# Two graph layers on one core: the second layer's gate product as seven block products instead of a dense one

## The chip, the core and the metric

The kernel runs on one core of a Trainium2 chip. The core has a matrix engine (TensorE; PE in the profile, its weight loads PEld), VectorE (DVE), ScalarE (ACT), GpSimd (POOL) and SyncE (SP), whose queue issues all DMAs of this kernel, 16 DMA engines, an on-chip memory (SBUF) and the accumulators behind the matrix engine (PSUM: 8 banks of 128 x 512 floats). The metric is the device time of one execution in microseconds.

## The reference

x has 128 graphs of 64 nodes and 768 features, adj says which nodes are joined. Two layers follow each other, each on the rectified layer norm of x and added to x.

```
h = relu(layernorm(x))                                    # layer 0: 6 heads of 128
x = x + softmax(q k^T / sqrt(128) masked by adj) v Wf + bf    # q, k, v = h Wq + bq, ...
s = relu(layernorm(x))                                    # layer 1: 12 heads of 64
h = s W ;  logits = leaky(w_src . tanh(h) + w_dst . tanh(h)^T), masked by adj
f = elu(softmax(logits) h + b)
gate = sigmoid(s H_w^T + H_b)
x = x + gate * f + (1 - gate) * s
```

All matrix products but the attention's are 768 x 768. s is called the state below, s H_w^T the gate product.

## The kernel before

*Tiling.* Four graphs make a group of 2 x 128 rows (two row tiles t = 0, 1), so there are 32 groups (GROUPS). Operands are split into a high and a low half in 16 bits, and a product is three matrix products (high x high, high x low, low x high). The rows of a group are brought to the engine's order by DMA transposes on SP (`transpose_rows` and `transpose_blocks`, L597 and L603).

*Steps.* Step i (`one(i, ...)` of each engine, called by `steps`, L546) works on layer 0 of group i, on the first part of layer 1 of group j = i - 1, and on the end of layer 1 of group p = i - 2. Steps 3 to 30 are one loop body; 0, 1, 2 and 31 to 33 are written out with what they lack or have more. Each engine's instructions stand in the order of its own `one`, and engines wait for each other by semaphores, so an instruction that waits holds up all behind it on its engine.

*PE in a steady step:* first query product of group i, with output block products 4 to 6 of group j between its parts; second query product; attention of p, tile 0; first key product; attention of p, tile 1; second key product; value product 0; scores; value product 1; layer 1's products for tiles 0 and 1 (`project_h`); gate product for tile 0 (`project_gate`, L910); contexts of layer 0; gate product for tile 1 with the operands of the logits (`logit_operands`, L923) after its first third; logits (L939); output block products 0 to 3 of group i. A dense product of a row tile (`project_rows`, L757) is 18 matmuls of 512 columns and 18 of 256.

*Output blocks.* The output product (Wf) of groups 2 to 30 is already done as seven block products (`form_product`, L1007): rows tile x feature half and weights cut in 2 x 2 blocks of 384 x 384; sums of blocks on both sides make seven products do for eight. Each is nine matmuls of 384 columns. The seven "forms" of the weights (four blocks, of which one is not used, and four sums T1 to T4) were stored in HBM in the first steps, and each group loads them again into four slots that take the place of Wf in SBUF (`slot`, L216; `next_forms`, L634; `late_forms`, L644): six forms, 12 DMAs of 288 KB a group, T2 stays. The other side's sums are made by VectorE (`whole_sums`, L1476; `low_sums`) and ScalarE (`high_sums`), and VectorE adds each product to x (`add_form`, L1506).

*VectorE in the stretch that the change touches:* biases of the queries, the low half of the state (`low_part`, L1265: whole - high, 768 wide, two tiles), the first output's division (`output_first`, L1317), bias of the first keys (L1272), output gating for tile 0 (`output_elu`, `output_gated`), second output, bias of the second keys, moments of the next x, gating for tile 1, `low_values` (L1406), scores and softmax of layer 0, in it the low half of the next group's state (again `low_part`). Later: low half of layer 1's values, source and target terms as reductions of GpSimd's products (L1456, L1461), their split into three parts (L1550 to L1556), the gate argument for tile 0 (L1540: PSUM x scale + bias), low context, sums of contexts, spread of the target terms over the heads (L1563), gate argument for tile 1, then output blocks and masking.

*GpSimd:* addition of the kept state (L2315), bias of the output (L2310), products of tanh with the source and target rows (L2343, L2344), bias of the output product (L2386). *ScalarE:* normalised rows, high half and whole (L1897), the kept state once more (L1938), exponentials, tanh, evictions.

*SP in a steady step:* transposes of layer 1's probabilities; of the state's high and low half; loads of the next rows and of three forms; two stores of y; two moves of x; transposes of layer 0's probabilities (4) and of the next group's state (4); three more forms; probabilities again.

## Time and profile before

| | |
|---|---|
| median of 3 runs | 2475.27 us (2474.31 to 2479.05) |
| profiled execution | 2474.52 us, span 2472.7 us |
| granted TensorE clock | 0.996 |
| busy share of the span | PE 98%, DVE 80%, ACT 42%, POOL 31% |
| DMA | 52.1% of 16 engines' time, 141 GB/s |

The span runs from the first to the last instruction. Busy is the time in which an engine executes; matmuls are pipelined, so a row's duration is longer than the distance to the next row. The chain of waits is followed back from the last instruction to what released each piece. In a timeline a row gives start, duration, engine, line, operation, and in brackets the idle time before it with what ended it. DMA rows give the time from issue to landing.

### The profile page before, as it was taken

Reading aid. Unit: us, or ns where it says so; the run is one execution under the profiler, and the core shown is the slowest. Engines: PE = TensorE matmul, PEld = TensorE weight load, DVE = VectorE, ACT = ScalarE, POOL = GpSimd, SP = SyncE. Lnnn points to the kernel's source line nnn. Section 1 sums busy time; section 2 is a strip of 40 time slices with the busy share of each in tenths; the row PEclk is TensorE's granted clock in tenths of the full one; section 3 lists DMA queues with packets and bytes.
Section 4 is the critical chain, followed back from the end, with each engine's and each line's share of the span. In section 5 each row is a group of like instructions: output and inputs, shape, how many; then the busy total and the mean of one; then the engine's idle time right before and its main releaser. Section 6 shows DMA issues by size and latency. Waiting matters only on the chain.

```text
span 2472.7 us, 56637 instructions
## 1 busy us (share of the span) xinstructions
PE 2433.9 (98%) x22660; PEld 1744.9 (71%) x22691; DVE 1966.4 (80%) x2978; ACT 1045.5 (42%) x1356; POOL 764.5 (31%) x531
## 2 busy tenths in 40 slices
PE   8899999999999999999999999999999999999997
PEld 6666777766777767777767777667777667777675
DVE  7877788787788787787887787877887877877867
ACT  6434443444443444343444443444434444434444
POOL 0223323233313233323233222333232333232341
PEclk9999999999999999999999999999999999999999
DMA  7365655545555445555445555455555555554552
GB/s 263 92 146 151 145 148 144 126 144 146 151 149 140 124 145 136 159 146 151 116 145 140 154 146 135 132 150 143 147 142 128 144 146 151 150 140 124 143 120 53
DMA packets 607738, 349.47 MB, mean 141 GB/s; under 512 B 516305, under 2 KB 533201, under 8 KB 607697
## 3 DMA queue, kind: packets, MB, share of 16 engines
q1 hardware_dynamic: 607696, 348.88, 52.1%
q8 instruction: 31, 0.51, 0.1%
q14 instruction: 11, 0.08, 0.0%
HBM read 172.60 MB, written 29.88 MB: 82 GB/s over the span
## 4 chain that ended last, share of the span: by engine, by line
PE 91%; DVE 4%; ACT 1%; issue 1%; DMA 1%; SPq 1%; POOL 0%; DVEq 0%; POOLq 0%
PE pair_prj L762 43%; PE pair_prj L788 14%; PE pair_att L788 14%; PE pair_prj L1044 12%; PE pair_att L806 3%; PE pair_att L889 2%; PE pair_att L905 1%; DVE w_lo L1222 1%; PE pair_att L951 1%; SPq L600 0%; SPq L606 0%; ACT w_hi L1893 0%; DMA arena<-in_L_gnn_Wq 0%; DMA arena<-arena 0%; DVE w_top L1184 0%
## 5 line engine op out<-in xcount | busy, mean ns | idle before, releaser
L762 PE MATMUL pair_prj<-w_hi,arena 128*128 128x512 f16 (+1 forms) x4776 | 1121.2, 325 | 3.5 <-DVE arena L1472 2.1
L762 PE MATMUL pair_prj<-w_lo,arena 128*128 128x512 f16 (+1 forms) x2388 | 776.8, 325 | 0.0
L762 PEld LDWEIGHTS pair_prj<-w_hi,arena 128*128 128x128 f16 x4776 | 467.4, 98 | 309.5 <-issue 3.6
L788 PE MATMUL pair_prj<-arena,w_hi 128*128 128x256 f16 x2376 | 394.2, 273 | 2.6 <-DVE arena L1272 2.2
L788 PE MATMUL pair_att<-arena,w_hi 128*128 128x256 f16 x2160 | 360.0, 273 | 0.0
L762 PEld LDWEIGHTS pair_prj<-w_lo,arena 128*128 128x128 f16 x2388 | 233.9, 98 | 148.2 <-issue 0.8
L788 PE MATMUL pair_prj<-arena,w_lo 128*128 128x256 f16 x1188 | 324.7, 273 | 0.0
L2284 POOL TENSOR_TENSOR rstd<-var_eps,minus_half 128x2 f32<-128x2 f32 x62 | 87.2, 1406 | 748.0 <-DVE var_eps L1241 737.9
L788 PE MATMUL pair_att<-arena,w_lo 128*128 128x256 f16 x1080 | 294.4, 273 | 0.0
L1044 PE MATMUL pair_prj<-w_hi,arena 128*128 128x384 f16 x870 | 250.2, 326 | 0.0
L788 PEld LDWEIGHTS pair_prj<-arena,w_hi 128*128 128x128 f16 x2376 | 228.8, 98 | 29.5 <-DVE arena L1272 2.4
L2343 POOL TENSOR_TENSOR arena<-arena,src_row 128x768 f32<-128x768 f32 x62 | 111.7, 1801 | 418.2 <-ACT arena L2000 413.3
L788 PEld LDWEIGHTS pair_att<-arena,w_hi 128*128 128x128 f16 x2160 | 211.3, 98 | 36.9
L1897 ACT ACTIVATE h_hi<-arena,shift,rstd 128x768 f16<-128x768 f32 x124 | 120.6, 1019 | 189.0 <-DVE shift L1246 189.0
L1922 ACT ACTIVATE p_place<-p_place 128x768 f32<-128x768 f32 x62 | 52.3, 844 | 344.0 <-DVE p_place L1605 344.0
L2310 POOL TENSOR_TENSOR arena<-arena,b_row 128x768 f32<-128x768 f32 x60 | 108.5, 1808 | 220.8 <-DVE arena L1317 220.8
L2315 POOL TENSOR_TENSOR arena<-arena 128x768 f32<-128x768 f32 x60 | 108.8, 1813 | 152.6 <-ACT arena L1938 152.6
L1516 DVE SCALAR_TENSOR_TENSOR arena<-pair_prj,w_undo,arena 128x384 f32<-128x384 f32 x203 | 124.8, 615 | 33.3 <-PE pair_prj L1044 33.3
L1268 DVE TENSOR_TENSOR arena<-arena,h_hi 128x768 f16<-128x768 f32 x124 | 118.5, 987 | 38.4 <-ACT arena L1897 38.4
L2000 ACT ACTIVATE arena<-pair_prj,w_undo 128x768 f32<-128x768 f32 x62 | 55.8, 900 | 194.9 <-PE pair_prj L762 194.9
L2344 POOL TENSOR_TENSOR arena<-arena,dst_row 128x768 f32<-128x768 f32 x62 | 132.8, 2142 | 0.0
L1897 ACT ACTIVATE arena<-arena,shift,rstd 128x768 f32<-128x768 f32 x128 | 123.9, 1013 | 10.1 <-DVE shift L1673 5.0
(244 smaller groups left out, 3975.2 us busy)
## 6 DMA issues: line engine op xcount, KB each, us to landing
w_hi<-forms SPq DMA_DIRECT2D x179, 288.0 KB, 4.3
w_lo<-forms SPq DMA_DIRECT2D x179, 288.0 KB, 4.9
arena<-in_x SPq DMA_DIRECT2D x63, 768.0 KB, 4.3
out<-arena SPq DMA_DIRECT2D x64, 384.0 KB, 2.3
arena<-arena SPq DMA_DIRECT2D x31, 768.0 KB, 3.5
arena<-arena SPq DMA_TRANSPOSE x372, 3.2
arena<-in_L_gnn_Wq SPq DMA_DIRECT2D x2, 1152.0 KB, 9.5
arena<-in_L_gnn_Wk SPq DMA_DIRECT2D x2, 1152.0 KB, 10.6
```

Of the source, the lines that this page charges most:

```text
L762: mm = nc.tensor.matmul(pair[:, lo:hi], lhs(a, k), weight(m, k, b)[:, lo:hi], start=(k == 0 and n == 0), stop=(k == KT - 1 and n == 2))
L788: mm = nc.tensor.matmul(pair[:, c * 256:(c + 1) * 256], weight(m, k, a)[:, o:o + P], (ht0_hi, ht0_lo)[b][:, k, :], start=(k == 0 and n == ...
L806: mm = nc.tensor.matmul(place, pt[:, a, :], hv, start=(n == 0), stop=(n == 2))
L1044: mm = nc.tensor.matmul(place, terms[a][:, k, :], w, start=(opens and k == 0 and q == 0), stop=(k == 2 and q == 2), skip_group_check=not o ...
L1268: nc.vector.tensor_tensor(h_lo[:, t, :], rows[:, t, :], h_hi[:, t, :], ALU.subtract)\
L1516: nc.vector.scalar_tensor_tensor(x1[:, t, columns(half)], place, col(w_undo, WF), x1[:, t, columns(half)], ALU.mult, ALU.add).then_inc(x1_ ...
L1897: return nc.scalar.activation(dst[:, t, :], src[:, t, :], ACT.Relu, bias=shift[n][:, t:t + 1], scale=rstd[n][:, t:t + 1])
L2284: nc.gpsimd.tensor_tensor(rstd[n][:], var_eps[n][:], minus_half[:], ALU.pow).then_inc(rstd_ready[n], 1)
L2310: nc.gpsimd.tensor_tensor(o, o, b1_row[:].unsqueeze(1).broadcast_to([P, H1, E1]), ALU.add)\
L2315: nc.gpsimd.tensor_tensor(held(g)[:, t, :], held(g)[:, t, :], scratch(t, g)[2], ALU.add)\
L2343: nc.gpsimd.tensor_tensor(by_src, th, src_row[:], ALU.mult).then_inc(src_prod, 1)
L2344: nc.gpsimd.tensor_tensor(by_dst, th, dst_row[:], ALU.mult).then_inc(dst_prod, 1)
```

## The change

In groups 2 to 29 (`seven_gate`) the gate product too is cut in 2 x 2 blocks of 384 x 384 and done as seven block products (`gate_form`), from forms of the gate's weights. VectorE makes four sums of state blocks from the whole rows, ScalarE their high halves, VectorE their low halves, and SP transposes them (four more transposes a step). All seven forms of Wf and five of the gate's are loaded in each step, two of the gate's stay (`gate_unit`). ScalarE copies four partial results out of PSUM, VectorE adds three, GpSimd adds the gate's bias. The order on PE becomes: gate blocks 0 to 3, contexts, block 4, operands of the logits, blocks 5 and 6, logits, output blocks 0 to 3. The low half of the next group's state is made by GpSimd instead of VectorE. In step 2 the gate's weights are loaded whole, GpSimd makes their four sums, ScalarE and VectorE split them, and SP stores 16 half forms; the closing step loads Wf and the gate's weights back whole (16 DMAs instead of 8). Some semaphores are merged, with the same waits.

```diff
+        def seven_gate(g):
+
+            return not isinstance(g, int) or 2 <= g <= GROUPS - 3
...
+                def first_forms():
+                    sp.wait_ge(forms_stored, GATE_STORED)
+                    for n, form in ((1, B11), (2, B21), (3, T3), (0, T2)):
+                        load_form(n, form)
+
+                def gate_forms():
+                    for n, form in enumerate((B11, T3, T2, B21)):
+                        after_held(sp, transposes_held, f_psum, f_before(j) + 4 + n)
+                        load_form(n, FORMS + form)
+
+                def last_gate_form():
+                    after_held(sp, transposes_held, g_psum, g_before(j) + 1)
+                    load_form(0, FORMS + B22)
+
+                def output_forms():
+                    for n, form in ((1, B11), (2, B21), (3, T3)):
+                        after_held(sp, transposes_held, g_psum, g_before(j) + n + 1)
+                        load_form(n, form)
+                    after_held(sp, transposes_held, g_psum, g_before(j) + 7)
+                    load_form(0, T2)
 
                 def late_forms():
-                    for n, form in enumerate((T4, T1, B22)):
-                        after_held(sp, transposes_held, f_psum, f_before(i) + 1 + n)
-                        load_form(n, form, slot_landed[n])
+                    for n, form in ((1, T4), (2, T1), (3, B22)):
+                        after_held(sp, transposes_held, f_psum, f_before(i) + n)
+                        load_form(n, form)
...
+                def turn_sums(part):
+                    for pair in range(2):
+                        if part:
+                            after_held(sp, transposes_held, state_sums, 6 * (j - 2) + 5 + pair)
+                        else:
+                            after_held(sp, transposes_held, state_hi, 2 * (j - 2) + 1 + pair)
+                        sp.dma_start_transpose(turned_sums(pair, part), (state_high, state_low)[part][pair])\
+                            .then_inc(state_landed, DMA)
 
...
+                        after_held(sp, transposes_held, g_psum, g_before(j))
                     transpose_rows(1, 0, ht1_hi, j)
+                    if seven_gate(j):
+                        turn_sums(0)
                 if mid:
...
-                    next_forms()
+                if mid and seven_gate(j):
+                    turn_sums(1)
+                    gate_forms()
...
+                if mid and seven_gate(j):
+                    last_gate_form()
+                    output_forms()
...
+                def gate_form(n):
+
+                    s = j - 2
+                    if n == 0:
+                        pe.wait_ge(h_ready, 2 * j + 1)
+                    elif n == 1:
+                        pe.wait_ge(state_landed, 4 * DMA * (s + 1))
+                    elif n == 2:
+                        pe.wait_ge(gate_copied, 4 * s + 1)
+                    elif n == 3:
+                        pe.wait_ge(h_ready, 2 * j + 2)
+                    elif n == 4:
+                        pe.wait_ge(weight_loaded[WF][0], 5 * DMA)
+                        pe.wait_ge(gate_copied, 4 * s + 3)
+                    elif n == 6:
+                        pe.wait_ge(gate_summed, 3 * s + 2)
+                    if n < 4:
+                        pe.wait_ge(slot_landed[n], slot_filled(n, i, 1))
+                    elif n == 6:
+                        pe.wait_ge(slot_landed[0], slot_filled(0, i, 2))
+
+                    def state(part):
+                        ht = (ht1_hi, ht1_lo)[part]
+                        return (ht[:, 0:3, 0:P], turned_sum(3, part), turned_sum(2, part), ht[:, 3:6, 0:P],
...
+                if mid and seven_gate(j):
+                    gate_form(4)
+                    logit_operands()
+                    gate_form(5)
+                    gate_form(6)
+                    logits()
+                    form_product(i, 0)
+                    for n in range(1, 4):
+                        form_product(i, n)
                     return
...
+                def state_sums_made():
+
+                    s = 6 * (j - 2)
+                    first, second = [[rows[:, t, h * QUARTER:(h + 1) * QUARTER] for h in range(2)] for t in range(T)]
+                    dve.wait_ge(full_made[1], 2 * j + 2)
+                    dve.wait_ge(o_psum, 2 * p + 1)
+                    nc.vector.tensor_tensor(state_whole[1], second[0], second[1], ALU.add).then_inc(state_sums, 1)
+                    nc.vector.tensor_tensor(state_whole[3], first[0], second[0], ALU.subtract).then_inc(state_sums, 1)
+                    dve.wait_ge(state_sums, s + 1)
+                    nc.vector.tensor_tensor(state_whole[2], state_whole[1], first[0], ALU.subtract)\
+                        .then_inc(state_sums, 1)
+                    dve.wait_ge(state_sums, s + 3)
+                    nc.vector.tensor_tensor(state_whole[4], first[1], state_whole[2], ALU.subtract)\
+                        .then_inc(state_sums, 1)
+
+                def state_lows():
+
+                    for pair in range(2):
+                        dve.wait_ge(state_sums, 6 * (j - 2) + 4)
+                        dve.wait_ge(state_hi, 2 * (j - 2) + 1 + pair)
+                        nc.vector.tensor_tensor(state_low[pair], sums_place[:, pair * C:(pair + 1) * C],
+                                                state_high[pair], ALU.subtract).then_inc(state_sums, 1)
+
+                def add_gate(n):
+
+                    t, half = ((0, 0), (1, 1), (1, 0))[n]
+                    dve.wait_ge(g_psum, g_before(j) + 4 + n)
+                    dve.wait_ge(gate_copied, 4 * (j - 2) + 1 + n)
+                    nc.vector.scalar_tensor_tensor(gate[:, t, columns(half)], gate_place(3 + n), col(w_undo, WG),
+                                                   gate[:, t, columns(half)], ALU.mult, ALU.add)\
+                        .then_inc(gate_summed, 1)
...
+                if mid and seven_gate(j):
+                    state_sums_made()
...
+                if mid and seven_gate(j):
+                    state_lows()
...
@@ -1780,8 +2025,6 @@
                     shift0()
                     if nxt and not second:
                         low_values(1)
-                        low_part(0, 0, 2 * i + 1)
-                        low_part(0, 1, 2 * i + 2)
...
+                if mid and seven_gate(j):
+                    h_low(0)
+                    h_source(0)
+                    h_target(0)
+                    h_low(1)
+                    h_source(1)
+                    h_target(1)
+                    split_source_and_target()
+                    add_gate(0)
+                    context_low(0)
+                    add_gate(1)
+                    for n in (0, 2, 1, 3):
+                        whole_sums(n)
+                    spread_over_heads(0)
+                    spread_over_heads(1)
+                    add_gate(2)
+                    low_sums(2, 1)
+                    add_form(i, 0)
+                    low_sums(1, 2)
+                    last_context_low()
+                elif mid:
...
+                def high_state(pair):
+
+                    act.wait_ge(state_sums, 6 * (j - 2) + 4)
+                    act.wait_ge(p0_lo_made, j)
+                    nc.scalar.activation(state_high[pair], sums_place[:, pair * C:(pair + 1) * C], ACT.Copy)\
+                        .then_inc(state_hi, 1)
+
+                def copy_gate(n):
+
+                    t, half = ((0, 0), (1, 1), (1, 0), (0, 1))[n]
+                    form = (0, 1, 2, 6)[n]
+                    act.wait_ge(g_psum, g_before(j) + form + 1)
+                    if n == 0:
+                        act.wait_ge(y_ready, 2 * p + 2)
+                    nc.scalar.activation(gate[:, t, columns(half)], gate_place(form), ACT.Copy,
...
+                if last and seven_gate(j):
+                    h_from_kept(0, p)
+                    high_state(0)
+                    high_state(1)
+                    end_output_exp(0, p)
+                    output_parts(1, p)
...
+                if isinstance(i, int) and i == 2:
+                    high_gate_term(T1, 5)
+                    act.wait_ge(o_psum, 2)
+                    high_gate_term(T3, 6)
+                    high_gate_term(T2, 7)
+                    act.wait_ge(forms_stored, GATE_HIGH_STORED)
+                    act.wait_ge(weight_ready, made_ready(GATE_TERM, T1))
+                    high_gate_term(T4, 8)
...
+                def low_part(t):
+
+                    pool.wait_ge(full_made[0], 2 * i + t + 1)
+                    nc.gpsimd.tensor_tensor(h_lo[:, t, :], rows[:, t, :], h_hi[:, t, :], ALU.subtract)\
+                        .then_inc(lo_made[0], 1)
+
+                def sum_gate_term(form, left, right, done):
+                    pool.wait_ge(terms_summed, done)
+                    nc.gpsimd.tensor_tensor(gate_term_of[form], gate_term_of[left], gate_term_of[right], ALU.subtract)\
+                        .then_inc(terms_summed, 1)
+
+                def add_gate_bias(t):
+
+                    pool.wait_ge(gate_copied, 4 * (j - 2) + 4)
+                    pool.wait_ge(gate_summed, 3 * (j - 2) + (1, 3)[t])
...
                     add_h(0, p)
                     add_bias(0)
+                if third:
+                    pool.wait_ge(weight_loaded[WV][0], 2 * DMA)
+                    sum_gate_term(T1, T3, T1, 4)
+                    pool.wait_ge(weight_loaded[WV][1], 2 * DMA)
+                    sum_gate_term(T3, T2, T3, 5)
+                if last:
                     add_bias(1)
+                if third:
+                    sum_gate_term(T2, T2, T1, 6)
+                    sum_gate_term(T4, T4, T2, 7)
...
                         keep_copy()
+                    if nxt and not second:
+                        low_part(0)
...
+                    if seven_gate(j):
+                        add_gate_bias(0)
+                        add_gate_bias(1)
```

## Rows read from the trace of the kernel before

**Rows 1.** The page: the chain that ended last by engine; one group of VectorE.

```profile
PE 91%; DVE 4%; ACT 1%; issue 1%; DMA 1%; SPq 1%; POOL 0%; DVEq 0%; POOLq 0%
...
L1516 DVE SCALAR_TENSOR_TENSOR arena<-pair_prj,w_undo,arena 128x384 f32<-128x384 f32 x203 | 124.8, 615 | 33.3 <-PE pair_prj L1044 33.3
```

**Rows 2.** Chain of waits, a steady step: start us, duration us, what.

```profile
1177.02 1.55 PE pair_att L889 x48
1178.57 23.50 PE pair_prj L762 x144
1202.08 1.16 PE pair_att L905 x72
...
1209.36 0.05 issue
...
1210.01 5.85 PE pair_prj L1044 x36
...
1253.42 23.50 PE pair_prj L762 x144
```

**Rows 3.** Timeline of GpSimd, same step, idle time before in brackets.

```profile
1161.26 1.81 POOL L2315 TENSOR_TENSOR arena<-arena 128x768 f32<-128x768 f32 x1 [5.09 <-ACT arena L1938]
1163.02 1.80 POOL L2310 TENSOR_TENSOR arena<-arena,b_row 128x768 f32<-128x768 f32 x1
...
1191.39 1.80 POOL L2343 TENSOR_TENSOR arena<-arena,src_row 128x768 f32<-128x768 f32 x1 [13.61 <-ACT arena L2000]
1193.16 2.53 POOL L2344 TENSOR_TENSOR arena<-arena,dst_row 128x768 f32<-128x768 f32 x1
...
1200.95 1.80 POOL L2386 TENSOR_TENSOR arena<-arena,bf_row 128x768 f32<-128x768 f32 x1
```

**Rows 4.** Timeline of VectorE, ahead of the logits of the same step.

```profile
1202.07 0.73 DVE L1550 CAST parts_place<-src_dst 128x48 bf16<-128x48 f32 x1
...
1203.42 1.01 DVE L1540 SCALAR_TENSOR_TENSOR arena<-pair_prj,w_undo,bg_row 128x768 f32<-128x768 f32 x1
...
1207.27 1.81 DVE L1563 TENSOR_TENSOR arena<-pair_prj,of_head 128x768 bf16<-128x768 f32 x2
```

**Rows 5.** Timeline of SP's queue, the same step.

```profile
1201.18 2.56 SPq L600 DMA_TRANSPOSE arena<-arena  x2
```

**Rows 6.** DMA issues in 1211.5:1212.3, then in 1165.3:1168.9 (KB each, us to landing).

```profile
w_hi<-forms SPq DMA_DIRECT2D x1, 288.0 KB, 2.8
w_lo<-forms SPq DMA_DIRECT2D x1, 288.0 KB, 3.1
...
w_hi<-forms SPq DMA_DIRECT2D x3, 288.0 KB, 4.8
w_lo<-forms SPq DMA_DIRECT2D x3, 288.0 KB, 5.2
```

**Rows 7.** Timeline of ScalarE, the whole rows of the state.

```profile
1158.33 1.93 ACT L1897 ACTIVATE arena<-arena,shift,rstd 128x768 f32<-128x768 f32 x2
```

**Rows 8.** Timeline of VectorE, first half of the same step.

```profile
1159.38 1.88 DVE L1268 TENSOR_TENSOR arena<-arena,h_hi 128x768 f16<-128x768 f32 x2 [1.14 <-ACT arena L1897]
...
1161.51 1.14 DVE L1317 SCALAR_TENSOR_TENSOR arena<-pair_att,w_undo,rinv 128x384 f32<-128x384 f32 x2
...
1171.87 1.01 DVE L1272 SCALAR_TENSOR_TENSOR arena<-pair_prj,w_undo,bk_col 128x768 f32<-128x768 f32 x1
...
1179.57 0.95 DVE L1406 SCALAR_TENSOR_TENSOR p_place<-pair_prj,p_place 128x768 f16<-128x768 f32 x1
...
1192.78 1.23 DVE L1451 SCALAR_TENSOR_TENSOR arena<-p_place,arena 128x768 f16<-128x768 f32 x1 [2.56 <-ACT arena L2182]
```

**Rows 9.** Timeline of GpSimd and VectorE in step 2.

```profile
195.26 1.80 POOL L2310 TENSOR_TENSOR arena<-arena,b_row 128x768 f32<-128x768 f32 x1 [7.29 <-DVE arena L1317]
...
197.03 1.81 POOL L2315 TENSOR_TENSOR arena<-arena 128x768 f32<-128x768 f32 x1
...
203.22 0.95 DVE L1406 SCALAR_TENSOR_TENSOR p_place<-pair_prj,p_place 128x768 f16<-128x768 f32 x1
```

287 lines of the change are left out of this document (208 added, 79 removed).

## The prediction

> **What bounds the kernel now.** I read the page first: the matrix engine makes up 91% of the chain that ended last, so time is saved only where PE works less, and lost wherever it waits [rows 1]. The chain of waits of one steady step shows the pieces: the reader is to see that PE's pieces follow each other with one hole, 0.05 us, in front of the logits, and that the run of 144 matmuls returns after 1253.42 - 1178.57 = 74.85 us, the period of a step [rows 2]. Those 144 are four dense products of one size (second value product, the two products of the second layer, first gate product), so one costs 23.50 / 4 = 5.88 us. The four output block products take 5.85, so one block of nine 384-column matmuls costs 1.46 us. Last I read the timelines of GpSimd, VectorE, SP and ScalarE over the same step, for what lies just behind PE.
>
> **The change, part by part.**
>
> *PE work, 28 steps (groups 2 to 29).* Removed 2 x 5.88 = 11.75, added 7 x 1.46 = 10.24 us [rows 2]: **-1.5 us a step**, 42 us in all if nothing else binds.
>
> *What is late in front of the logits.* Let the second-layer products end at 1178.57 + 3 x 5.88 = 1196.2 as now. Four gate blocks end at 1202.05, the contexts (1.16) at 1203.2, the fifth block at 1204.7, the sixth, with the small operand products before it, at 1206.3; the seventh could end at 1207.8. Two things are not ready then. (a) VectorE. It cannot begin the source/target split sooner: it gets the second target product from GpSimd, whose next row starts at 1200.95 [rows 3], reduces it (some 0.95), and runs from the cast at 1202.07 to the end of the second head spread at 1207.27 + 1.81 = 1209.08 without a hole [rows 4]. The change takes one gate argument of 1.01 out of this stretch and puts in two 384-wide additions of 0.62 [rows 1, 4]: the spread ends at 1209.3. The logits need it. (b) The seventh block's weights. Their load stands on SP behind eight transposes, the last of which leave SP at 1201.18 + 2.56 = 1203.74 [rows 5]. On an idle queue a high half lands 2.8 us after issue and a low half 3.1 after its own issue 0.4 later, the pair after 3.5 [rows 6]: with 0.2 us between issues the weights are there at 1207.4, 1207.6 with more loads behind, and the block ends at 1209.1. So both logits are done at 1209.7 to 1209.9, against 1210.01 now [rows 2]: **+1.45 us a step** of new waiting. The loads that follow (three output forms, then the fourth when the seventh block is through) come one 288 KB half every 0.8 us, as the middle halves of six do (4.8 and, issued 0.4 later, 5.2) [rows 6]: the eighth half at 1213.2, the tenth at some 1214.4, about when the fourth output block starts. Bounds of (a) and (b) together: +1.25 (VectorE alone) to +2.5 (weights 1 us late).
>
> *VectorE earlier in the step.* Four 384-wide sums and two 768-wide low halves come in between the second query bias and the output gating; only later do two low halves of the next state leave. The sums need both full rows of the new state, which ScalarE ends at 1158.33 + 1.93 = 1160.26 [rows 7]; a 384-wide operation without a wait takes under 0.62, and two of the four wait for one before, so they would end at 1162.4. At 1161.26 GpSimd begins its addition of the kept state, 1.81 us [rows 3]. Do these two disturb each other? The rows say that they can: the target product that GpSimd starts at 1193.16 takes 2.53 instead of 1.80, and VectorE's operation beside it 1.23 instead of 0.95 [rows 3, 8]; the cast of 48 columns at 1202.07 takes 0.73 and ends just when GpSimd's addition of 1200.95 does (1202.75) [rows 3, 4]. So I let GpSimd come in between the third and the fourth sum: these end at 1164.05, the two low halves of the state (1.88) at 1165.9, the first output at 1167.3, where it now ends at 1161.51 + 1.14 = 1162.65 [rows 8]. GpSimd's bias starts then and not at 1163.02 [rows 3]: 4.3 us later. Behind it everything is a series (bias, ScalarE's exponential, gating, second output, second key bias), so the key bias ends at 1172.88 + 4.3 = 1177.2; the scores, which want it, start at 1177.02 now [rows 2, 8]: 0.2 us late. The next normalisation and gating, which again wait for GpSimd and ScalarE, follow; the low values end at some 1185.0 instead of 1180.5 [rows 8], while PE wants them after the second value product, 1184.45: in all **+0.7 us a step**. Without the disturbance all of this is 1.7 us earlier and the cost is 0. If the wait also passes on to the exponential, the clearing of the gaps and the tanh (ScalarE, one after the other), with GpSimd's moved low halves in the way of VectorE's subtraction, it is 1.6. It cannot be below 0: nothing leaves VectorE before this point. I take 0.7, since three rows show GpSimd and VectorE holding each other up for a whole instruction.
>
> The Trainium skill, page "SBUF — State Buffer", section "Who interferes with whom", says it as a rule: a VectorE instruction with two inputs in SBUF shares a port with a GpSimd instruction that reads SBUF, and whoever comes first keeps it for the whole instruction. The new sums and the moved low halves are of just that kind. By the rule the term stays at 0.7 or more, without it it is 0; the trace agrees with it in the 2.53 and the 1.23.
>
> *The low halves moved to GpSimd.* Two at some 1.8 us, in a stretch in which GpSimd idles for 13.61 us before the row at 1191.39 [rows 3]: nothing, if the products that follow start on time. They give VectorE back 1.9 us from 1186 on. ScalarE's new copies and gate evictions lie in its idle time before the context rows and behind, GpSimd's two bias additions and ScalarE's two tanh beside output products: nothing, and up to 0.5 if one of them stands in front of the logits' eviction.
>
> *SP.* Four more transposes (1.3 each) and six more pairs of loads (1.0 a pair). Early in the step SP runs some 5 us later, but its next wait is for the second store, and it is back in time for the block transposes: nothing; what is left is (b).
>
> *Once, in step 2.* The four sums of the gate's weights are made here: GpSimd gets four of 1152 elements (1.5 x 1.8 = 2.7 us each), in part before, in part behind its bias at 195.26; its last addition, now at 197.03, starts at 202.3 [rows 9]. VectorE's last gating and low halves of the sums (four, some 1.3 each) come behind that, and the low values, at 203.22 now [rows 9], at 210.8, whereas PE wants them at 209.2. The scores then wait until all forms are stored (213.7), which puts off the softmax by 10 us, the block transposes by 5 and the x rows further; the logits come 6 to 7 us later than now: **+6.5 us**, bounds +2 and +12. The closing step loads eight more quarters (6.4 us of transfer) well ahead of use: nothing.
>
> *Sum.* 28 x (-1.5 + 1.45 + 0.7) + 6.5 = 18 + 6.5 = +25 us. The profiled execution took 2474.5 (span 2472.7, and 1.8 around it), 0.75 below the median of the runs, 2475.3; on the median the forecast is **2500 us**.
>
> **The rivals.**
> *R1: the saving is eaten, and no more.* VectorE and GpSimd pass each other, the 0.7 is 0. For it: which of the two goes first between two sums hangs on some 0.05 us. Then 28 x (-0.05) + 6.5: 2480; from 2472 (no cost in step 2) to 2485.
> *R2: a good part is kept.* If GpSimd's product and the split come sooner, and the weights land sooner than an idle queue's 3.5 us, so that PE waits only some 0.6 us before the logits: 28 x (-0.9) + 6.5 = -19: 2456; all kept, 2440. Against it: VectorE's stretch from 1202.07 has no hole [rows 4].
> *R3: the delay feeds itself.* From the point at which low values, exponential and gaps push ScalarE's first tanh past the end of its product (some 1 us more than I forecast), the transposes, the weights' load and the logits all move with it: 28 x 1.6 + 6.5 = +51: 2526.
> *R4: the blocks don't run at 1.46.* Against it: the output blocks have the same shape and run at it [rows 2]. I give it nothing of its own.
>
> **How the numbers follow.** Forecast (2486 to 2513) 0.45; R1 0.25, R2 0.15, R3 0.15. About 0.2% (5 us) is what can be told from no change. Faster by more: R2 and a little of R1, 0.18; within: most of R1, 0.18; slower: the rest, 0.64. The range leaves out the far half of R2 and of R3: 2462 to 2528; the likeliest case's own is 2486 to 2513.
>
> **What would show it.** In the profile after: PE's share of the chain falls; the chain of one step has a wait before the logits (released by VectorE's spread or by the forms' landing) and smaller ones before the scores and the first product of the second layer (released by VectorE); GpSimd's addition of the kept state or VectorE's fourth sum is longer than 1.81 and 0.62; the gate blocks take 1.46 each; the first steps take some 6 us more. A period below 74.5 us with no wait before the logits would prove the main step wrong; a wait of 1.4 there but none before the scores, R1.

## The result

The changed kernel takes **2585.4 us** (2583.4 to 2589.6, four runs) against 2475.4 of the kernel before: 1.0444 times, 95% interval [1.0426, 1.0462]. Forecast were 2500 (2462 to 2528). The direction was right, the size was 110 us instead of 25.

Page of the changed kernel: engines with their busy share, then the chain that ended last ("issue" is time in which an engine waited for nothing that the profile shows).

```profile
PE 2436.8 (94%) x22408; PEld 1720.6 (67%) x22439; DVE 2158.4 (84%) x3120; ACT 1148.8 (44%) x1528; POOL 993.6 (38%) x649
...
issue 31%; DVE 24%; SPq 13%; ACT 12%; POOL 8%; PE 6%; DMA 6%; POOLq 0%; ACTq 0%; DVEq 0%
```

PE was 91% of the chain [rows 1] and is 6% of it now: the order of the work is set through VectorE, SP and GpSimd. Scores of steps 2, 3 and 31, kernel before (start us, duration us):

```profile
201.73 1.62 PE L889 MATMUL pair_att<-arena 128*64 128x64 f32 x48
...
277.76 1.62 PE L889 MATMUL pair_att<-arena 128*64 128x64 f32 x48
...
2374.60 1.62 PE L889 MATMUL pair_att<-arena 128*64 128x64 f32 x48
```

and the changed kernel:

```profile
201.82 1.62 PE L1027 MATMUL pair_att<-arena 128*64 128x64 f32 x48
...
294.23 1.62 PE L1027 MATMUL pair_att<-arena 128*64 128x64 f32 x48 [0.29 <-DVE arena L1466]
...
2481.84 1.62 PE L1027 MATMUL pair_att<-arena 128*64 128x64 f32 x48
```

Step 2 takes 92.4 instead of 76.0 (+16.4), the 28 steps from 3 on 2187.6 instead of 2096.8 (+90.8, 3.24 each); of the 109.0 by which the span grew, 1.8 lie elsewhere. What PE waits for in the changed kernel (us in total, times, longest):

```profile
PE pair_prj L1181 <- DMA w_lo<-forms: 63.0, 28, 3.2
PE pair_att L1027 <- DVE arena L1466: 25.7, 29, 2.3
...
PE pair_att L1094 <- issue: 3.1, 14, 0.2
```

Per step: 63.0 / 28 = 2.25 us before the seventh gate block (L1181) for its weights, (25.7 - 2.3) / 28 = 0.84 before the scores, 0.1 before the logits. And something that no row of before showed. Stretches of one step (from:to, length, busy time of PE, PEld, DVE, ACT and POOL, granted clock, DMA share, GB/s): the sixth block, the hole, the seventh block with the logits.

```profile
1261.50:1263.70 2.20, 2.20 (x17) 1.09 (x15) 2.20 (x5) 0.92 (x3) 1.85 (x2) 1.00 0.68 136
1263.70:1265.80 2.10, 0.09 (x1) 0.00 (x0) 2.06 (x5) 1.35 (x4) 0.00 (x0) 1.00 1.06 387
1265.80:1269.20 3.40, 3.14 (x12) 1.72 (x14) 2.39 (x4) 1.38 (x4) 0.21 (x1) 0.61 1.01 372
```

Behind the hole the granted clock is 0.61 for 3.4 us: mostly the lower level, 1.2 GHz. From the seventh block's start to the first query product PE needs 9.5 to 10.1 us in 16 of the 28 steps and 8.1 to 8.5 in the others, by their starts in the timeline; the mean of all is 9.04 and that of the others 8.23, so the low clock costs 9.04 - 8.23 = 0.8 us a step.

The hole itself, on PE:

```profile
1263.30 0.33 PE L1181 MATMUL pair_prj<-w_lo,arena 128*128 128x384 f16 x1
1263.47 0.33 PE L1181 MATMUL pair_prj<-w_hi,arena 128*128 128x384 f16 x1
1265.84 0.32 PE L1181 MATMUL pair_prj<-w_hi 128*128 128x384 f16 x1 [2.04 <-DMA w_lo<-forms]
```

A hole costs more than the idle time listed for it. The last row before it lasts 0.33 us, but without a wait the next would have started 0.16 to 0.17 after it, as that row does after the one above. From start to start it is 2.37 us here, so 2.2 are lost where 2.04 are listed: some 0.16 more for each hole.

Why the weights are late: SP's queue in that step, and the landing of the second half of the seventh block's weights (KB, us from its issue at 1262.32),

```profile
1250.74 5.36 SPq L671 DMA_TRANSPOSE arena<-arena  x4
1256.44 2.54 SPq L665 DMA_TRANSPOSE arena<-h_hi  x2
1259.09 2.56 SPq L665 DMA_TRANSPOSE arena<-arena  x2
1261.84 0.43 SPq L697 DMA_DIRECT2D w_hi<-forms  x1
...
w_lo<-forms SPq DMA_DIRECT2D x1, 288.0 KB, 3.4
```

The load goes out at 1261.84, 8.5 us after the first gate block's start (1253.34), where the forecast had some 7.7 [rows 5], and the second half lands 3.9 us later (1262.32 + 3.4), where it had 3.5 to 3.7 [rows 6]. ScalarE's probabilities, which the first transposes wait for, are late, because its exponential is. VectorE:

```profile
1218.02 2.16 DVE L1732 TENSOR_TENSOR arena<-arena 128x384 f32<-128x384 f32 x1
1220.21 0.56 DVE L1735 TENSOR_TENSOR arena<-arena 128x384 f32<-128x384 f32 x1
...
1243.70 2.36 DVE L1625 TENSOR_TENSOR p_place<-p_place,max 128x768 f32<-128x768 f32 x1
```

and GpSimd:

```profile
1217.94 1.82 POOL L2628 TENSOR_TENSOR arena<-arena 128x768 f32<-128x768 f32 x1 [5.09 <-ACT arena L2203]
...
1243.61 3.97 POOL L2662 TENSOR_TENSOR arena<-arena,h_hi 128x768 f16<-128x768 f32 x2 [4.85 <-ACT arena L2162]
```

and ScalarE's exponential:

```profile
1246.10 0.84 ACT L2476 ACTIVATE p_place<-p_place 128x768 f32<-128x768 f32 x1 [0.96 <-DVE p_place L1625]
```

The third state sum takes 2.16 us beside the kept state's addition (1.82, as in [rows 3]), its like without a neighbour 0.56; the softmax subtraction (some 0.96) takes 2.36 beside the moved low half, and the exponential waits for it.

Step 2 on PE: scores, then the second value product, then the contexts,

```profile
216.62 0.59 PE L900 MATMUL pair_prj<-w_hi,arena 128*128 128x512 f16 x1 [7.23 <-DVE p_place L1600]
...
240.34 2.10 PE L1043 MATMUL pair_att<-arena,p_place 64*128 64x64 f16 x72 [3.32 <-DMA arena<-arena]
```

and its clock behind the first of these holes:

```profile
216.60:221.60 5.00, 4.98 (x12) 1.74 (x13) 2.67 (x4) 2.88 (x4) 3.24 (x2) 0.50 0.89 298
```

7.2 + 3.3 us of holes; three dense products take 20.4 us instead of 17.6, the contexts 2.1 instead of 1.2, and the first 18 matmuls of the gate product behind them 3.9 (242.38 to 246.27) instead of 2.1, all in part at the lower clock: 5.4 us. With the holes that is 16.0 of the 16.4.

### The profile page after: what moved, and what is told of

The parts are those of the page before. It is cut to its first block, busy times and chain, and to the rows that moved or that the text cites. A ratio compares the mean times of both kernels' runs of the same rounds, so it can differ in the third digit from the quotient of the medians.

```text
span 2581.7 us, 58735 instructions
## 1 busy us (share of the span) xinstructions
PE 2436.8 (94%) x22408; PEld 1720.6 (67%) x22439; DVE 2158.4 (84%) x3120; ACT 1148.8 (44%) x1528; POOL 993.6 (38%) x649
## 4 chain that ended last, share of the span: by engine, by line
issue 31%; DVE 24%; SPq 13%; ACT 12%; POOL 8%; PE 6%; DMA 6%; POOLq 0%; ACTq 0%; DVEq 0%
SPq L671 6%; SPq L665 6%; DMA w_lo<-forms 4%; PE pair_prj L900 3%; DVE p_place L1625 3%; DVE arena L1535 2%; DVE bn_out L1422 2%; PE pair_prj L1181 2%; DVE arena L1543 2%; DVE arena L1532 2%; ACT arena L2162 2%; POOL arena L2623 2%; POOL arena L2674 2%; POOL arena L2628 2%; ACT arena L2444 2%
## 5 line engine op out<-in xcount | busy, mean ns | idle before, releaser
L900 PE MATMUL pair_prj<-w_hi,arena 128*128 128x256 f16 (+1 forms) x3432 | 809.9, 326 | 14.9 <-DVE p_place L1600 7.7
L900 PE MATMUL pair_prj<-w_lo,arena 128*128 128x256 f16 (+1 forms) x1716 | 559.7, 326 | 0.0
L900 PEld LDWEIGHTS pair_prj<-w_hi,arena 128*128 128x128 f16 x3432 | 336.9, 98 | 245.0 <-issue 23.3
L1227 PE MATMUL pair_prj<-w_hi,arena 128*128 128x384 f16 x870 | 255.0, 330 | 1.7 <-issue 0.9
L900 PEld LDWEIGHTS pair_prj<-w_lo,arena 128*128 128x128 f16 x1716 | 168.5, 98 | 108.9 <-issue 1.9
L1181 PE MATMUL pair_prj<-w_hi 128*128 128x384 f16 x336 | 114.2, 340 | 63.0 <-DMA w_lo<-forms 63.0
L2662 POOL TENSOR_TENSOR arena<-arena,h_hi 128x768 f16<-128x768 f32 x58 | 114.2, 1991 | 143.3 <-ACT arena L2162 143.3
L2674 POOL TENSOR_TENSOR arena<-arena,bg_row 128x768 f32<-128x768 f32 x56 | 100.3, 1812 | 156.8 <-ACT arena L2331 156.8
L1181 PE MATMUL pair_prj<-w_hi,arena 128*128 128x384 f16 x504 | 136.6, 326 | 0.0
```

The lines of the kernel that those rows point to most:

```text
L900: mm = nc.tensor.matmul(pair[:, lo:hi], lhs(a, k), weight(m, k, b)[:, lo:hi], start=(k == 0 and n == 0), stop=(k == KT - 1 and n == 2))
L1181: mm = nc.tensor.matmul(place, state(a)[:, k, :], form(b)[:, k * QUARTER:(k + 1) * QUARTER], start=(opens and k == 0 and q == 0), stop=(k ...
L1227: mm = nc.tensor.matmul(place, terms[a][:, k, :], w, start=(opens and k == 0 and q == 0), stop=(k == 2 and q == 2), skip_group_check=not o ...
L2662: nc.gpsimd.tensor_tensor(h_lo[:, t, :], rows[:, t, :], h_hi[:, t, :], ALU.subtract)\
L2674: nc.gpsimd.tensor_tensor(gate[:, t, :], gate[:, t, :], bg_row[:], ALU.add).then_inc(g_ready, 1)
```

## The experiments

Times are medians; each ratio is against the kernel before, run beside it. "Per step" is from scores to scores.

**1. The clock alone.** The kernel before with one wait.

```diff
+                    def operands_and_wait():
+                        logit_operands()
+                        if not isinstance(i, int):
+                            pe.wait_ge(logit_rhs_ready, 2 * j + 1)
-                    project_gate(1, between=logit_operands)
+                    project_gate(1, between=operands_and_wait)
```

> The kernel before, with one added wait: in steps 3 to 30 TensorE, after the first third of the gate product's second tile and the logits' operands, waits until VectorE has made the first head spread. From the rows of before that is a hole of about 2.7 us (first third and operands done at 1205.5, spread done at 1208.2). Theory: after a hole of 2 us and more the granted TensorE clock falls to 0.5 for some us, whatever is being loaded, and this costs another 1.6 us a step as in the changed kernel: 28 x 4.3 = +120 us, 2596 us, and the rest of the gate product shows a granted clock well below 1. Rival: the low clock of the changed kernel comes from its 288 KB loads, which run beside the seventh gate block; then the hole alone is paid, 28 x 2.7 = +76 us, 2551 us, and the clock stays 1.00.

Measured: 2578.1 us, 1.0418 [1.0401, 1.0436]. The hole is 2.8 us in every step (79.6 / 28), but steps of 79.2 and 77.8 us alternate. Two steps in a row, hole and what follows:

```profile
1250.10:1252.90 2.80, 0.03 (x1) 0.00 (x0) 2.77 (x6) 2.24 (x6) 0.00 (x0) 0.89 0.00 0
1252.90:1254.90 2.00, 1.98 (x5) 0.74 (x6) 1.76 (x3) 0.00 (x0) 0.00 (x0) 0.50 0.00 0
...
1329.30:1332.10 2.80, 0.01 (x1) 0.00 (x0) 2.77 (x6) 2.23 (x6) 0.00 (x0) 1.00 0.00 0
1332.10:1334.10 2.00, 1.98 (x10) 0.92 (x11) 1.76 (x3) 0.00 (x0) 0.00 (x0) 1.00 0.00 0
```

The same hole is followed once by clock 0.50 (5 matmuls in 2 us), once by 1.00 (10). Nothing is being loaded (DMA share 0.00), so the loads are not the cause, the hole is. The theory's size was too large: I had taken the low clock for a cost of every step (1.6); it is 79.2 - 77.8 = 1.4, in every second step. 28 x 2.8 + 14 x 1.4 = 98 us; of the 102.8 measured, the 0.16 that each hole costs beyond its idle time is nearly the rest. Why one step and not the next was not tried.

**2. Weights early.** SP's order in steps 3 to 30.

```diff
+                if moved:
+                    after_held(sp, transposes_held, v_psum, 2 * i + 2)
+                    transpose_rows(0, 0, ht0_hi, i + 1)
...
+                if moved:
+                    last_gate_form()
+                    transpose_rows(0, 1, ht0_lo, i + 1)
...
-                    last_gate_form()
                     output_forms()
```

> The changed kernel, only SP's order changed in steps 3 to 30: the high half of the next state is transposed before layer 0's probabilities, and the load of the seventh gate block's weights is issued between these and the transposes of the low half, some 5.5 us earlier. Theory (two things are late in front of the logits, the weights and, 1 us sooner, VectorE's spread): the seventh block follows the sixth without a hole, the hole moves in front of the logits (1265.2 to 1267.4 in the step that was read), the clock still falls: 0.9 us a step less, 2560 us. Rival (only the weights are late): hole and low clock go, 3.9 us a step less, 2476 us.

Measured: 2536.0 us, 1.0244 [1.0227, 1.0261]: 49 us less than the change, 1.7 a step. The wait on the forms is gone and another stands in its place, as the theory had it:

```profile
PE pair_att L1100 <- DVE arena L1807: 54.9, 57, 1.8
```

This hole is in two pieces (1.56 and 0.36 us, 1.92 in all), and the clock does not fall behind it (columns as above: the first piece, then the logits with the second):

```profile
1167.20:1168.70 1.50, 0.00 (x0) 0.11 (x2) 1.50 (x3) 1.48 (x4) 0.00 (x0) 1.00 1.05 399
1168.70:1169.70 1.00, 0.59 (x3) 0.20 (x3) 1.00 (x3) 0.63 (x1) 0.85 (x1) 1.00 0.99 323
```

From the logits to the first query product PE needs 6.8 us in all 28 steps. That part of the theory was wrong; the 0.8 us of the low clock came back. The rival (only the weights are late) is out.

**3. First output block ahead of the logits**, on top of 2.

```diff
                     gate_form(6)
-                    logits()
                     form_product(i, 0)
+                    logits()
```

> As the run with the early weights, and the first output block stands ahead of the logits on TensorE. Theory: the block (1.46 us) fills most of the hole in front of the logits, 0.7 us are left, and the clock stays at 1.00: 3.1 us a step less than the changed kernel, 2498 us. Rival (the clock falls because of the loads, not of the hole): only the hole's time comes back, some 1.5 us a step, 2543 us, and the stretch still shows a clock near 0.6.

Measured: 2534.7 us, 1.0241 [1.0224, 1.0258], the same as 2. The hole before the logits falls to 0.4 us, and PE waits elsewhere:

```profile
PE pair_att L1033 <- DVE arena L1472: 34.7, 29, 2.3
PE pair_prj L1233 <- DVE arena L1702: 16.0, 27, 0.6
PE pair_att L1100 <- DVE arena L1807: 10.0, 27, 0.8
```

Neither theory had that. VectorE's low sums (L1702) now meet GpSimd's gate bias. VectorE, then GpSimd:

```profile
1244.84 1.48 DVE L1702 SCALAR_TENSOR_TENSOR arena<-arena,h_hi 128x384 f16<-128x384 f32 x1
1246.24 0.60 DVE L1719 SCALAR_TENSOR_TENSOR arena<-pair_prj,w_undo,arena 128x384 f32<-128x384 f32 x1
1246.77 1.63 DVE L1702 SCALAR_TENSOR_TENSOR arena<-arena,h_hi 128x384 f16<-128x384 f32 x1
```

```profile
1244.10 3.89 POOL L2680 TENSOR_TENSOR arena<-arena,bg_row 128x768 f32<-128x768 f32 x2 [3.55 <-ACT arena L2337]
```

The low sums take three times as long beside it; L1719, which has one input in PSUM, takes 0.60 as ever. The Trainium skill, page "SBUF — State Buffer", section "Who interferes with whom", says that too: outside VectorE's two-port modes, an instruction of it with at most one input in SBUF does not contend with GpSimd. The trace agrees for L1719 (0.60, against 1.48 and 1.63 for the low sums, which have two). But one input in SBUF is not always safe: the 48-column cast, which has one, takes 0.73 us in each step beside GpSimd's addition [rows 3, 4] and 0.19 at 150.80 in the changed kernel, where GpSimd is idle.

**4. Gate bias later**, on top of 3.

```diff
                     if seven_gate(j):
+                        pool.wait_ge(sum_lo_made, 4 * (i - 2) + 2)
                         add_gate_bias(0)
```

> As the run with the first output block ahead of the logits, and GpSimd adds the gate's bias only when VectorE has made two of the low sums. Theory: with the hole before the logits filled, what is left is VectorE and GpSimd in each other's way: the low sums take 0.55 instead of 1.48 and 1.63, the third output block does not wait (0.60), VectorE reaches the next state 1 to 2 us sooner and the hole before the scores (1.19) closes in part: 1.2 to 1.8 us a step less than that run, 2492 us. Rival: the additions then hold up the masking as much, and only 0.6 us a step come back: 2518 us.

Measured: 2510.6 us, 1.0147 [1.0129, 1.0165]: 24 us less than 3, between theory and rival. The low sums take 0.55, the 0.60 us are gone; but the masking's first operation now takes 2.04 (0.94 in run 3):

```profile
1236.51 0.55 DVE L1702 SCALAR_TENSOR_TENSOR arena<-arena,h_hi 128x384 f16<-128x384 f32 x1
...
1238.96 2.04 DVE L1816 SCALAR_TENSOR_TENSOR p_place<-p_place 128x768 f32<-128x768 f32 x1
```

**5. State sums undisturbed.** The change, with one wait.

```diff
+                    if seven_gate(j):
+                        pool.wait_ge(lo_made[1], 2 * j + 2)
                     add_h(0, p)
```

> The changed kernel, with one wait more on GpSimd: in steps 3 to 30 its addition of the kept state for tile 0 starts only when VectorE has made the four state sums and the two low halves of the state. Theory: the third sum takes 0.55 instead of 2.16 us, the output gating and all behind it come some 1.0 us sooner, the hole before the scores (0.85 a step) goes, and as the softmax, tanh and block transposes come sooner too, the hole before the seventh gate block shrinks from 2.2 to 1.5: 1.5 to 2 us a step less, 2535 us. Rival: the addition then holds up another operation by as much, or the delay comes from the number of new operations alone: no change, 2585 us.

Measured: 2546.8 us, 1.0289 [1.0271, 1.0308]: 39 us less than the change. The third sum takes 0.55, the hole before the scores is gone, the one before the seventh block is not: 62.4 us in 28 times. PE came earlier by as much as the weights did. So the theory holds for the scores, not for what I had hung on them. The profiled execution took 2556.7 us, 10 more than the median; its steps 3 to 30 are 26.7 us shorter than the changed kernel's, about what the scores' hole cost. Where the other executions won their further 10 us is not shown.

**6. Softmax subtraction undisturbed.** The change, with one wait in GpSimd's `low_part`.

```diff
                     pool.wait_ge(full_made[0], 2 * i + t + 1)
+                    if not isinstance(i, int):
+                        pool.wait_ge(shifted0, i + 1)
```

> The changed kernel, with GpSimd's low halves of the next state waiting until VectorE's softmax subtraction is done (steps 3 to 30). Theory: the subtraction takes 0.96 us instead of 2.36, exponential, gaps and the first tanh come up to 0.7 us sooner, the probabilities and SP's block transposes too, the seventh block's weights land 0.7 us sooner, the hole is 1.5 us, and the clock falls in fewer steps: 1 to 1.7 us a step less, 2545 us. Rival: the low halves then hold up VectorE's product of the probabilities instead, and nothing is won: 2580 us or more.

Measured: 2556.4 us, 1.0320 [1.0304, 1.0336]: 29 us less. The subtraction takes 0.96 and the hole before the seventh block 50.8 / 28 = 1.8 instead of 2.25: the exponential's delay was part of the weights' delay, a smaller one than the 0.7 expected. The clock falls in 5 steps of 28 instead of 16, as the theory had it: 28 x 0.45 + 11 x 1.4 = 28 us.

**7. Low half back on VectorE**, in the change.

```diff
                         low_values(1)
+                        low_part(0, 0, 2 * i + 1)
+                        low_part(0, 1, 2 * i + 2)
...
-                        low_part(0)
-                        low_part(1)
                     products(0)
```

> The changed kernel with the low half of the next state back on VectorE, at its old place behind the second low values. Theory: GpSimd's low halves hold up VectorE's softmax subtraction (2.36 us for 0.96) and with it the exponential, the clearing of the gaps and ScalarE's first tanh; without them tanh starts at the end of its product, SP's block transposes and the seventh block's weights come about 0.8 us sooner, the hole is 1.4 us: 2563 us. Rival: the moved low halves were a relief for VectorE; back there they put off the normalisation and all behind it by up to 1.9 us, and the time is 2585 us or more.

Measured: 2629.8 us, 1.0630 [1.0608, 1.0652]: 44 us more, as the rival had it. A new hole stands in the gate product:

```profile
PE pair_prj L1181 <- DMA w_lo<-forms: 69.7, 28, 3.5
PE pair_prj L1181 <- DVE arena L1664: 35.8, 28, 1.3
```

L1664 is the low half of layer 1's values, queued behind the low halves on VectorE. So in the changed kernel the move was a relief against their old place on VectorE.

**8. The move alone**, in the kernel before.

```diff
                         low_values(1)
-                        low_part(0, 0, 2 * i + 1)
-                        low_part(0, 1, 2 * i + 2)
+                        if isinstance(i, int):
+                            low_part(0, 0, 2 * i + 1)
+                            low_part(0, 1, 2 * i + 2)
...
+                    if not isinstance(i, int):
+                        for t in range(T):
+                            pool.wait_ge(full_made[0], 2 * i + t + 1)
+                            nc.gpsimd.tensor_tensor(h_lo[:, t, :], rows[:, t, :], h_hi[:, t, :], ALU.subtract)\
+                                .then_inc(lo_made[0], 1)
                     products(0)
```

> The kernel before with one part of the change alone: in steps 3 to 30 the two low halves of the next state are made by GpSimd instead of VectorE. The prediction had this at nothing. Theory now: GpSimd's first low half holds up VectorE's softmax subtraction by 1.4 us, ScalarE's exponential and first tanh start some 0.7 us late, and a hole of that size opens before the logits, which had 0.05: 28 x 0.7, 2495 us. Rival (the forecast's nothing; VectorE is relieved by 1.9 us and makes up for it): 2475 us.

Measured: 2474.5 us, 0.9996 [0.9986, 1.0005]. The subtraction is held up here too, and nobody waits for it. VectorE, then ScalarE:

```profile
1257.38 2.36 DVE L1427 TENSOR_TENSOR p_place<-p_place,max 128x768 f32<-128x768 f32 x1
```

```profile
1265.05 0.90 ACT L2001 ACTIVATE arena<-pair_prj,w_undo 128x768 f32<-128x768 f32 x1 [2.83 <-PE pair_prj L762]
```

The first tanh had 2.83 us to spare. The forecast's "nothing" was right for the part by itself. In the changed kernel the exponential does wait for the subtraction (its row in the result); that the state sums, which stand ahead on VectorE, had used up the slack is argued from the order there, no run tests it alone.

**9. Step 2 with little to prepare.** GpSimd's four sums for 8 columns, VectorE's low halves cleared.

```diff
-                    nc.vector.scalar_tensor_tensor(gate_t_low[form], gate_term_of[form], col(w_scale, WG),
-                                                   gate_t_high[form], ALU.mult, ALU.subtract)\
+                    nc.vector.memset(gate_t_low[form], 0.0)\
...
-                    nc.gpsimd.tensor_tensor(gate_term_of[form], gate_term_of[left], gate_term_of[right], ALU.subtract)\
+                    nc.gpsimd.tensor_tensor(gate_term_of[form][:, :, 0:8], gate_term_of[left][:, :, 0:8],
+                                            gate_term_of[right][:, :, 0:8], ALU.subtract)\
```

> The changed kernel, in which step 2 leaves out most of the preparation of the gate's forms: GpSimd makes the four sums for 8 of 384 columns, and VectorE clears the low halves of the sums instead of computing them; the highs, the 16 stores and all waits stay. Theory: the 21 us that steps 2 and 3 take more than before (scores to scores 92.4 and 80.3 us against 76.0 and 75.8, of which 3.2 are the steady loss of step 3) come from GpSimd's and VectorE's work, which stands ahead of the low values: the hole of 7.2 us, the low clock behind it (2.8) and part of the hole before the contexts (3.3) go: step 2 takes 79 to 82 us, in all 2573 us. Rival: the 16 stores and SP's order set it, and the hole stays or moves behind the scores: 2580 us or more.

Measured: 2582.7 us, 1.0432 [1.0413, 1.0450]; step 2 takes 86.55 us, 5.9 less than in the change. The hole before the second value product falls from 7.2 to 2.3, the one before the contexts grows from 3.3 to 5.2: VectorE, with the scores in hand, then waits for the last stores:

```profile
213.12 0.94 DVE L1609 TENSOR_SCALAR bias<-adj_u 128x128 f32<-128x128 uint8 x1 [4.23 <-DMA forms<-w_lo]
```

So some 6 of the 16 us are GpSimd's and VectorE's work, less than the theory's 10 to 13. That the rest lies with the stores is what this wait suggests; no run takes the stores away.

**10. Three shifts together**: 4 with the wait of 5, and both output biases behind the tanh products.

```diff
                     products(0)
-                    if early:
+                    if early and not seven_gate(j):
                         add_output_bias(0)
                     products(1)
+                    if early and seven_gate(j):
+                        add_output_bias(0)
                     if early:
                         add_output_bias(1)
```

> As the run with the later gate bias, and GpSimd's addition of the kept state waits for the state sums and low halves, and its bias of the output product stands behind both tanh products instead of between them (these and the spread come 0.7 us sooner). Theory: no hole over 0.3 us is left in the steady step, TensorE's clock stays at 1.00, and the saving of 1.5 us a step comes out less the 0.5 us by which TensorE's busy time is above the forecast: 28 x (-1.0) + 21 (steps 2 and 3) = -7, 2468 us. Rival: VectorE's added work itself sets the step, whatever GpSimd does: 2500 us or more.

Measured: 2504.3 us, 1.0119 [1.0101, 1.0137]: the rival's time, not its reason. The output biases now follow each other without a gap for VectorE, and an operation of 0.21 us in the split of source and target takes 1.75. VectorE, then GpSimd, then PE's largest wait:

```profile
1223.50 1.75 DVE L1794 TENSOR_TENSOR rest<-src_dst,parts_place 128x48 f32<-128x48 f32 x1
```

```profile
1221.61 3.58 POOL L2734 TENSOR_TENSOR arena<-arena,bf_row 128x768 f32<-128x768 f32 x2
```

```profile
PE pair_prj L1079 <- POOL dst_terms L2686: 23.1, 27, 0.9
```

**11. Kept apart.** As 10, with the wait of 6, and the second output bias behind the context sums.

```diff
-                    if early and seven_gate(j):
+                    if seven_gate(j):
                         add_output_bias(0)
-                    if early:
+                    elif early:
                         add_output_bias(1)
...
                     if seven_gate(j):
+                        pool.wait_ge(sum_made, 4 * (i - 2) + 4)
+                        add_output_bias(1)
                         pool.wait_ge(sum_lo_made, 4 * (i - 2) + 2)
                         add_gate_bias(0)
```

> The changed kernel with GpSimd and VectorE kept apart wherever the traces showed them in each other's way: seventh block's weights early, first output block ahead of the logits, addition of the kept state behind the low halves, low halves of the next state behind the softmax subtraction, first output bias behind both tanh products, second output bias behind the context sums, gate bias behind two low sums. Theory: the holes of the run with the three shifts (0.86 before the logits' operands, 0.45 at the logits) go, the step is 73.9 us: 28 x (-0.95) + 21 (steps 2 and 3) = -6, 2469 us. Rival: VectorE's own queue sets the step at 75.2: 2504 us as that run.

Measured: **2464.5 us, 0.9958 [0.9944, 0.9972]**: 11 us under the kernel before, with the whole of the change in it, and near the theory's 2469. Page of this run:

```profile
PE 2402.2 (98%) x22408; PEld 1716.5 (70%) x22439; DVE 2104.2 (86%) x3120; ACT 1147.2 (47%) x1528; POOL 996.7 (41%) x649
...
PE 83%; DVE 7%; DMA 3%; issue 3%; ACT 2%; SPq 1%; POOL 1%; DVEq 0%; POOLq 0%; ACTq 0%
```

PE sets the end again, a step takes 73.8 us (mean of steps 4 to 30) with 0.2 of holes, and the clock does not fall in it. VectorE is busy for 2104 us where the change had 2158, with the same instructions: its added work alone does not set the step. What did are SP's order (run 2) and the meetings with GpSimd (runs 4 to 6, 10), together; how much of the last 40 us is due to each of the waits that this run adds was not tried apart. The same order was not tried on the kernel before either, which has 0.05 us of holes a step to win. Steps 3 to 30 take 28.5 us less than before, step 2 still 15.9 more.

**12. Step 2's order on GpSimd**, on top of 11.

```diff
                     sum_gate_term(T3, T2, T3, 5)
+                    sum_gate_term(T2, T2, T1, 6)
                 if last:
                     add_bias(1)
+                    add_h(1, p)
                 if third:
-                    sum_gate_term(T2, T2, T1, 6)
                     sum_gate_term(T4, T4, T2, 7)
-                if last:
-                    add_h(1, p)
```

> As the run before it, and in step 2 GpSimd makes the third sum of the gate's weights ahead of the second output bias and the addition of the kept state ahead of the fourth sum. Theory: the second output's gating, the low halves of the sums and the low values come 4.3 us sooner, the hole of 7.2 before the second value product is 3 us, and the low clock behind it goes: 4 to 7 us less than that run, 2464 us. Rival: the stores and the probabilities take over the wait, as in the run with the thin preparation, where the hole before the contexts grew by 1.9 as the other shrank by 5: 2 us less.

Measured: 2465.6 us, 0.9958 [0.9944, 0.9971], no change; the hole in step 2 is 7.4. The third sum, moved, holds up the third operation of tile 0's gating instead (L1549, 0.96 in run 11). VectorE's rows there:

```profile
193.53 3.26 DVE L1549 SCALAR_TENSOR_TENSOR arena<-arena 128x768 f32<-128x768 f32 x1
196.82 0.96 DVE L1552 SCALAR_TENSOR_TENSOR arena<-arena 128x768 f32<-128x768 f32 x1
```

## Why the prediction was wrong

**PE's work, -1.5 a step: nearly right.** Run 11 has 73.77 - 0.22 = 73.55 us of work, the kernel before 74.85 - 0.05 = 74.80: -1.25.

**The new wait before the logits, +1.45: the step that failed.** Both late arrivals were named rightly, the weights (b) and, close behind, VectorE's spread (a), which run 2 uncovers. But the wait for the weights is 2.25 and not 1.45 (the forecast's own times, 1206.3 and 1207.6, make it 1.3). I put SP's transposes where they stood before, although I had pushed back VectorE's softmax myself; that was R3, to which I gave 0.15. Run 6 shows 0.45 us of it by undoing one cause. And a hole has a second price: 0.8 us a step at the lower clock, which no term had. Run 1 shows it on a kernel in which nothing else is changed. The Trainium skill, page "TensorE: Matmul & The Clock Gate", section "HAM oscillation — how this bites in real kernels", tells of a kernel that waits for a transfer in each tile and starts slow each time. The trace agrees on the kind of cost; here it falls on 16 of 28 steps, and on 14 of 28 in run 1.

**VectorE's backlog, +0.7: right in mechanism, nearly in size.** GpSimd's addition holds up a state sum, as forecast, though the third and not the fourth. The hole before the scores is 0.84 and another 0.1 stands before the second layer, where the forecast had 0.2 and some 0.5; run 5 takes the scores' hole away by moving one addition. The rows that the forecast leaned on show 0.3 to 0.7 us of delay, not a whole instruction; here it is 1.6.

**The low halves on GpSimd, 0: right alone (run 8), wrong in company (run 6, 29 us).** Run 7 shows that leaving them on VectorE would have cost 44 us more.

**Step 2, +6.5, bounds 2 to 12: too small.** It is 16.4: two holes of 10.5 together, where I had put one of 1.6 and a delay behind it, and 5.4 of low clock. VectorE's operations beside the 1152-wide sums take up to 3.3 instead of 0.96, as the rows of run 12 show, which I had priced as running side by side.

The sum of a step is now -1.25 + 2.25 + 0.84 + 0.2 + 0.8 = +2.84, and with 0.16 more for each of the two large holes +3.16 of the 3.24 measured. That the range failed has two reasons. I took the bounds of each wait and never let them add up: 28 x (-1.5 + 2.5 + 1.6) + 12 = +85, 2560 us. And even that is 25 us short, because the low clock, 28 x 0.8 = 22 us, had no term. One more sum of the forecast does not come out, and nothing rests on it: by its own pace the eighth half lands at 1207.6 + 6 x 0.8 = 1212.4, not 1213.2.

## What to carry to other kernels

Moving work from a full engine to idle ones is only worth what their meetings leave of it: list every operation of VectorE with two inputs in SBUF, and the casts, that will run beside one of GpSimd, and order GpSimd's so that they fall beside operations with an input in PSUM (0.60 us beside GpSimd as without it, run 3). A hole of 2 us on TensorE can cost more than its length, so look first at what it waits for: an earlier issue of one load won 49 us (run 2), while an output block put into the hole won nothing by itself (run 3), as PE then waited elsewhere. A part that costs nothing by itself (run 8) may be living on slack that another part of the same change uses up.

## What the runs showed that was not expected

- The same hole of 2.8 us lowered the granted clock to 0.50 in every second step and left it at 1.00 in the others (run 1); a hole of 1.56 us, interrupted after it by one matmul and 0.36 us, never did (run 2); holes of 1.8 us on the mean did in 5 steps of 28 (run 6).
- A 48-column operation of VectorE took 1.75 instead of 0.21 us beside a 768-wide one of GpSimd (run 10): the wait is what is left of the neighbour's operation, not its own length.
- SP's order alone lets the seventh weights go out 3.2 us after the first gate block's start (1158.48 and 1155.27) instead of 8.5 (run 2), at no price that PE's waits show.
